# A wait for landed gathers on POOL, once per sixteen, in the edge scores of a graph network

**Profile.** How to read it: one execution, slowest core, us unless ns; L and a number is a source line. 1 busy time by engine, 2 the same in 40 slices (tenths; PEclk the granted TensorE clock), 3 DMA queues, 4 the chain that set the end, 5 groups by cost and what they waited for, 6 DMA issues and landing times. The chain is left out here.

```text
span 6817.5 us, 97798 instructions
## 1 busy us (share of the span) xinstructions
PE 4309.5 (63%) x25220; PEld 3551.4 (52%) x25291; DVE 4729.0 (69%) x7258; ACT 2355.8 (35%) x3587; POOL 3720.2 (55%) x4217
## 2 busy tenths in 40 slices
PE   5888888110178846666645666664796666665597
PEld 2888888110067846666643333332795333333496
DVE  4677777688721137777756988887675998887674
ACT  5555555116522216666642211211221112111231
POOL 3677777000200037777754777774554777775453
PEclk9555555555578978888867988887897888888796
DMA  8799889994477843434325777775764777776662
GB/s 329 234 272 268 257 265 262 244 235 175 183 290 271 298 149 113 150 118 150 118 77 137 191 201 201 202 201 128 145 140 113 193 201 202 201 201 165 122 143 63
DMA packets 1472082, 1296.21 MB, mean 190 GB/s; under 512 B 1257993, under 2 KB 1297567, under 8 KB 1459038
## 3 DMA queue, kind: packets, MB, share of 16 engines
q1 hardware_dynamic: 902378, 671.59, 32.8%
q0 software_dynamic: 167008, 441.69, 24.1%
q10 hardware_dynamic: 402580, 181.62, 9.6%
HBM read 942.23 MB, written 351.27 MB: 190 GB/s over the span
## 5 line engine op out<-in xcount | busy, mean ns | idle before, releaser
L2502 POOL DMA_INDIRECT rows_p<-node_rows,stage_i x1632 | 1542.9, 945 | 646.7 <-issue 625.2
L2555 PE MATMUL psZ<-parts_r,hot_t 128*128 x3264 | 1244.2, 537 | 730.0 <-DVE lz L2621 718.4
L2555 PEld LDWEIGHTS psZ<-parts_r,hot_t 128*128 128x128 f32 x3264 | 713.6, 229 | 1258.5 <-issue 1103.2
L731 POOL DMA_INDIRECT rows_s<-hpx,hpST x784 | 739.8, 944 | 259.6 <-issue 241.2
L1961 POOL DMA_INDIRECT both<-table,srcI x784 | 739.9, 944 | 244.5 <-issue 238.6
L2629 DVE TENSOR_TENSOR psZ<-psZ,rows_p 128x1320 f32<-128x1320 f32 x408 | 625.9, 1534 | 226.2 <-DMA rows_p<-node_rows,stage_i 186.6
L749 PE MATMUL psP<-window,pair_hot 128*128 x3136 | 682.7, 408 | 104.7 <-DVE pair_run L828 71.8
L2585 ACT ACTIVATE near<-locs,node_lane 128x1536 bf16<-128x1536 uint8 x136 | 214.2, 1575 | 1489.6 <-DMA locs<-loc_rows 1489.5
L749 PEld LDWEIGHTS psP<-window,pair_hot 128*128 128x128 f32 x3136 | 659.0, 319 | 123.3 <-issue 123.2
L2936 PE MATMUL ps_steps<-A,xs 128*65 128x125 f32 x5184 | 580.0, 272 | 137.0 <-DVE A L2954 94.0
L2621 DVE SCALAR_TENSOR_TENSOR lz<-psZ,att 128x1320 f32<-128x1320 f32 (+2 forms) x428 | 642.2, 1500 | 8.4
(11 more groups left out here) (543 smaller groups left out, 7008.6 us busy)
## 6 DMA issues: line engine op xcount, KB each, us to landing
tile<-adj SPq DMA_DIRECT2D x168, 781.2 KB, 5.2
xs<-x_src SPq DMA_DIRECT2D x432, 128.0 KB, 3.1
x_src<-rows_p SPq DMA_DIRECT2D x204, 256.0 KB, 4.0
hpx<-stage ACTq DMA_DIRECT2D x25, 2048.0 KB, 7.1
window<-hpx SPq DMA_DIRECT2D x196, 256.0 KB
dst_runs<-pair_run SPq DMA_DIRECT2D x28, 1792.0 KB
eaT<-in_ea SPq DMA_DIRECT2D x28, 1792.0 KB
adj<-tile SPq DMA_DIRECT2D x42, 781.2 KB
```

Source lines behind the costliest of these rows:

```text
L731: pool.indirect_dma_start(rows[:, k, j, :], None, g.hpx, bass.IndirectOffsetOnAxis(g.hpST[:, x * K + j:x * K + j + 1], 0)).then_inc(got[k] ...
L2502: pool.indirect_dma_start(rows[:, k, j, :], None, g.node_rows, bass.IndirectOffsetOnAxis(stage[:, k, j:j + 1], 0)).then_inc(got[k], 16)
L2555: last = pe.matmul(psZ[:, n % 2, j, 0:ZH], hot[:, k, col * CE:(col + 1) * CE], parts[:, bass.ds(at[col], 1), :].rearrange("p o c -> p (o c)"),
```

**Starting point.**

| what | value |
|---|---|
| median of 3 runs | 6820.49 us (6817.3 to 6822.53) |
| profiled execution, its time | 6819.05 us |
| its span | 6817.5 us |
| DVE busy | 4729.0 us (69%) |
| PE busy | 4309.5 us (63%) |
| POOL busy | 3720.2 us (55%) |
| first and last gather of the score stages (L2502) | start at 3659.4 and 6261.8 us |

**Task.**

```python
xl = (x @ Wl + bl).reshape(n_nodes, H, C)
xr = (x @ Wr + br).reshape(n_nodes, H, C)
e = jax.nn.leaky_relu(xl[src] + xr[dst], NEG_SLOPE)
alpha = jnp.einsum('ehc,hc->eh', e, att)
...
a[:, :, None] * xl[src]   # weighted sums over dst
...
h = relu(gatv2_layer(x, ...)); h = relu(gatv2_layer(h, ...)); return h @ Wfc + bfc
```

**Modification.** POOL's loop runs 17 times over 6 slot fills in place of 34 times over 3. After every second fill, so after 16 gathers, POOL waits until the 8 gathers of the fill just issued have landed, that is for the same count that SyncE and DVE wait for. The gathers, their order and all other engines are as before.

```diff
@@ -2492,15 +2492,18 @@
                 pool.wait_ge(put, 16)
                 for k in range(TB):
                     pool.wait_ge(tab_put[k], 16 * ((NWR + TB - 1 - k) // TB))
-                with pool.Fori(0, NK // 2) as i:
-                    for k in range(SLOTS):
-                        pool.wait_ge(index_in[k], i * 16 + 16)
-                        pool.wait_ge(used[k], i + 1)
-                        pool.wait_ge(stored[k], i * 16 + 16)
+                with pool.Fori(0, NK // 4) as i:
+                    for part in range(2 * SLOTS):
+                        turn, k = i * 2 + part // SLOTS, part % SLOTS
+                        pool.wait_ge(index_in[k], turn * 16 + 16)
+                        pool.wait_ge(used[k], turn + 1)
+                        pool.wait_ge(stored[k], turn * 16 + 16)
                         pool.sem_inc(staged, 1)
                         for j in range(KS):
                             pool.indirect_dma_start(rows[:, k, j, :], None, g.node_rows,
                                                     bass.IndirectOffsetOnAxis(stage[:, k, j:j + 1], 0)).then_inc(got[k], 16)
+                        if part % 2:
+                            pool.wait_ge(got[k], turn * (16 * KS) + 16 * KS)
 
             @block.tensor
             def _(pe):
```

More of the change, by code:

```diff
@@ L2415, in gat_edges @@
     MORE = ST * len(SELF)
-    assert SB * ST == NB and KC // G == HALF and EACH % 2 == 0 and KS * SLOTS == TURN and GS * G == KS and KC % G == 0
+    assert NK % 4 == 0 and SB * ST == NB and KC // G == HALF and EACH % 2 == 0 and KS * SLOTS == TURN and GS * G == KS and KC % G == 0
     with phase(nc) as s:
```

**Estimate beforehand.** POOL was taken to bound the edge scores, its gathers and issue gaps filling 751 us of a 750 us stretch. 100 waits of 6.7 us add 670 us, 7490 us in all; the forecast was 7470 us, between 7040 and 7540.

**After the run.** Change in run time: +4.4%.

The kernel with the change takes 7115.66 us (median of 8 runs, 7108.49 to 7125.53), the kernel before 6820.21 us in the runs beside it (median of 8, 6809.53 to 6825.59): a ratio of 1.0437, 95% interval 1.0426 to 1.0449, so 295 us slower. The prediction was on the right side and more than twice too far: 7470 us was forecast, and 7115.66 lies in the range of 7040 to 7540 but near its lower end. The range held because it was wide enough to reach down to the price that the prediction did not choose.

A forecast was written before the change was run, and what follows sets the result against it.

The forecast's parts named there:

- the price that the prediction did not choose: At POOL's waits in the edge scores: 2.75 us from gather end to landing, as in mid-stream, 245 us, 7065 us in all.
- what paces the stage: In the edge scores, POOL fills 751 us of a 750 us stretch; DVE, busy 693 us, follows.
- the number of waits, and the loop: In POOL's gather loop: 102 waits, 100 on the path; the halved number of loop turns gives nothing visible back.
- the price of one wait: At each POOL wait: gather end to landing, less the 0.3 us gap, 6.7 us; 670 us for 100 waits.
- the second position: A layer's last gather, where nothing follows: 7.05 us to landing in the first layer, about 7 us in the second.
- the prediction's own sum: Whole kernel: 100 waits of 6.7 us add 670 us, 7490 us in all; the forecast given was 7470 us.
- The prediction's other case: At POOL's waits: landing 2.75 us after the gather's end, as in mid-stream; 245 us added, 7065 us in all.
- The strongest way to an unchanged time: Edge scores: gathers land as POOL ends them, DVE's 57 us free hides the rest; near 6820 us, within 0.2% chance 0.04.

**Why the prediction was right in kind and its size twice too large.**

**Main cause of the measured outcome.** The kernel became 295 us slower (6820.21 to 7115.66 us, ratio 1.0437) because POOL, which sets the pace of the edge scores, stands still after every sixteenth gather until that gather's data has landed, and then needs a further moment to start again: 3.27 us on average (about 3.1 in the middle of a loop turn, 3.6 at its end), in place of the usual 0.3 us between gathers. POOL's idle time before the gathers rose from 646.7 to 941.9 us, by 295.2 us, while the gathers stayed at 945 ns each. With as many waits in the same loop, but each for data whose last gather was issued eight gathers ago and has long landed, the time was back at 6825.03 us (before: 6825.15 us beside it). With each wait one gather behind the gather that it waits for, the cost fell to 155 us; with twice as many waits it was 580 us.

**Right: what paces the stage.** The prediction took POOL to be the engine without slack, from 561.6 us of gathers and 189.7 us of gaps in a 750 us stretch, and DVE to be the one that follows. That held: the growth of POOL's idle time, 295.2 us, came out whole in the time, and DVE's wait for rows grew with it, from 186.6 to 458.0 us.

**Right: the number of waits, and the loop.** It counted 102 waits, 100 of them on the path, and put the effect of the loop with half as many turns at nothing. The profile after counts 100 such waits, and the same loop with waits that are met on arrival took the time of the kernel before, ratio 1.0000 (0.999 to 1.0009).

**Wrong: the price of one wait.** The prediction priced a wait at the time from a gather's end to its landing, less the usual gap, and had two such times: 2.75 us where other gathers follow, 7.0 us at a layer's end, where none do. The step that failed is the choice between them: a POOL that waits is in the second position, "with nothing behind the gather", and so pays 7.0 - 0.3 = 6.7 us, 670 us for 100 waits. A wait cost 2.97 us, and 295 us came. (The stated 7470 us is also 20 us under the prediction's own sum, 7490, for no given reason.)

The 7 us were read correctly from the trace, but they come from an exception. The last eight columns of a layer hold nothing but padding edges, and all of these read source row 0. With different rows for the padding edges, and again nothing behind them, the last slot landed about 2.3 and 2.15 us after its last gather in place of 7.05 and 7.0. So what made the landing late was the repeated row and not the missing gathers behind it. The changed kernel shows both in one trace: the slots at which POOL stands still land 2.4 us (median) after their last gather, with nothing behind them, while the last slots of the two layers, all padding, still take 7.2 and 6.9 us. The right size could be read before the change: in the kernel before, the median landing of 198 slots is 2.4 us after the last gather's end.

The prediction's other case, 2.75 us and 7065 us, was near and still 50 us short: its landing was somewhat long, but it put POOL's restart at nothing. In the trace the waited gather lands some 2.3 to 2.4 us after its end, and POOL needs another 0.7 us, at a loop end 1.1, before its next gather begins.

The Trainium skill, page "DMA: Bandwidth & Descriptors", section "Anatomy of one DMA — SWDGE (gpsimd) path", gives a DMA issued from GpSimd a fixed cost of about 2.0 us, most of it the wait for the target memory's receipt. The landing in this trace, about 2.3 us after the end of POOL's gather instruction, is of that size; how much of it is the receipt no run here shows.

**The other side.** The strongest way to an unchanged time was that sixteen gathers land as POOL ends them and DVE hides the rest. Neither happened: in the changed kernel no slot at which POOL waits landed earlier than 2.18 us after its last gather, and DVE's spare time did not shorten POOL's standstill, since it is POOL that DVE waits for.

**What to carry to other kernels.**

A wait for a landing, put on the engine that issues and that paces the stage, costs the landing plus the restart each time, here about 3 us over the usual gap; put eight gathers later, where the landing had already come, the wait cost nothing that could be measured here. When a price is taken from one place in a trace, the start or the end of a loop is a poor one: compare it with places whose data are ordinary (here 198 landings with a median of 2.4 us stood beside two of 7), and look at what the indices hold there.

**What the runs showed of the hardware that was not expected.**

Gathers whose 128 indices name the same row land later: a slot of eight columns with such padding landed 7.0 us after its last gather, with different rows 2.15 to 2.3 us, while POOL's gather instructions took a median of 946 ns in both. A slot with 2.75 such columns landed after 3.5 us, with different rows after 2.3. In the slot at a layer's end all eight columns are padding alone. The kernel keeps 32 further columns for edges that run from one block of 128 destination nodes into the next; 3125 nodes have at most 24 such places, so at least eight of the 32 are left over, and these repeat column 783, whose 128 edges are all padding. Each of the eight gathers thus reads row 0 128 times; in the run with different rows each reads 128 different rows, the same 128 in all eight. Why the repeated reads are slower, and whether it matters that the row is row 0, was not measured.

A loop end that is hidden while POOL issues gathers without a wait (the gap stays 0.30 us) goes with some 0.5 us more behind a wait there (3.55 against 2.98 us); no run varies the loop end alone.

Behind every thirteenth wait POOL makes one more pause, between the first and the second gather, which the profile calls issue (here the second gather behind the seventh wait, from POOL's timeline of the kernel after):

```profile
3825.35 0.94 POOL L2503 DMA_INDIRECT rows_p<-node_rows,stage_i  x1 [2.05 <-issue]
```

There are eight of these in the kernel with the change and 14 in the one with a wait after every fill, again thirteen waits apart; the kernel before and the one whose waits are met on arrival have none at these places. The cause is not known.
